# A graph network on one core: every fourth piece of the counts loaded plainly and turned on chip in the pass by source

## The chip, the cores and the metric

The kernel runs on one core of a Trainium2 chip. The metric is the device time of one execution in microseconds, the median of several runs.

## The reference, cut to what matters

Four layers of a graph network over 6250 nodes of 64 features and 206250 edges. Each layer sums node rows over the edges. The third one, in which the change lies, sums by source node, with weights of the degrees:

```python
def spmm(x):
    return jax.ops.segment_sum(vals[:, None] * x[col], row, num_segments=n)
h1 = embed + spmm(embed)
h2 = spmm(embed * embed)
return h1 @ W1.T + b1 + (h2 @ W2.T + b2)
```

The kernel folds the two dense products ahead of the sum, so that one sum over edges is left: a table of 64 columns, scaled by the root of the degree, is added up over the edges of each source node.

## The kernel before, in words

A first stage counts edges into a dense matrix `a_d` in HBM: 49 blocks of 128 target nodes, each with a line of 49 x 128 source nodes, in bf16. The layers' sums are then dense matrix products of a table of node rows with these counts. Five such passes follow each other (`RUN`): two over `a_d` by target, two over the weighted `w_d`, and the pass by source (`BY_SRC`), which needs the counts the other way around. A last stage works edge by edge.

A pass has 13 quads (four blocks of 128 result nodes, the last quad one block) of 7 pieces. A piece holds 7 x 4 blocks of 128x128 counts, 896 KB (the last quad's: one block instead of four). The pass by source has 91 pieces, numbered i = 7 x quad + j. Each is brought by one transposing DMA (L1862) into one of ten slots of the `arena`; slot i % 10 is loaded again when TensorE has used piece i - 10 (`piece_used`). Pieces 8 and 9 lie over the sorting buffers of the stage before and wait for the last sort (`placed`).

TensorE's step i: wait for the piece, `sum_counts` (7 matmuls of 512 columns with the high and middle parts of the table, L2645, and 7 with 64 columns of weights for the low part, L2652, into bank 1), and at j = 0 `turn_sums` of the quad before (L2617). The normalisation and dense products of a group of seven blocks (a "part") are spread over later steps by `part_steps`: two halves of a turn (L891), then a dense product (L921 in this pass; L929 and L930 for the part left over from the pass before). In the first quad the last part of the pass before is still to do: halves at steps 4 and 5, dense product at step 5; and piece 6 needs its table (`table_here`).

ScalarE at each quad copies the low sums out of bank 1 (`lay_lows`, L1963) and at some steps has a turned half to copy (L940). At j = 0 of a quad that follows the end of a part (quads 0, 2, 4, 6, 7, 9, 11) it takes the square root of the part's variances (`roots`, L1928): it waits for `root_in`, which VectorE signals after it has taken the turned sums (L2220) and gone through the normalisation (L2197 to L841). ScalarE, like the other engines, runs its program in order:

```python
for n in range(BACK_FROM, RUN_QUADS):
    for j in range(PIECES):
        part_steps(n * PIECES + j)
    lay_lows(n)
```

SyncE's queue issues the pass's loads in order, among them two stores of the sorted grid after the tenth load and, from the sixth quad on, the stores of finished tables (L1847).

Of the kernel before, what the change touches and what calls it, by code (L numbers as in the profile page):

```python
# [11 lines left out]
P = 128  # L12
# [52 lines left out]
QUAD = 4  # L65
QUADS = -(-BLOCKS // QUAD)
PIECE = 7
PIECES = BLOCKS // PIECE
STREAMS, PIECE_SLOTS, W_SLOTS = 7, 10, 4
PIECE_B = 2 * PIECE * QUAD * P  # L70
ACT_COUNTS = 4
TPB, RCH = 36, 14
BUCKETS = BLOCKS + 1
OWN_FROM = 6
# [3 lines left out]
SORTED = [b for b in range(BLOCKS) if b not in GATHERED]  # L78
# [43 lines left out]
def build(nc, x_in, src_in, dst_in, w_in, edges_in, halves_in, firsts_in, coarse_in, mats_in, rows_in, qb_in, e2b_in, out):  # L122
    from contextlib import ExitStack
    ctx = ExitStack()
    with ctx:
# [6 lines left out]
        sem = sems_of(ctx)  # L132
# [11 lines left out]
        a_d = dram("a_d", [BLOCKS, P, LINE], BF16)  # L144
# [14 lines left out]
        ident_b = sb("ident_b", [P, P], BF16)  # L159
# [11 lines left out]
        x = sb("x", [P, BLOCKS * D])  # L171
# [223 lines left out]
        def bank(k):  # L395
            return acc[:, k * BANK:(k + 1) * BANK]
# [40 lines left out]
        with scope:  # L437
            sem = sems_of(scope)
# [23 lines left out]
        with scope:  # L462
            sem = sems_of(scope)
            streamed = [sem(f"streamed{s}") for s in range(STREAMS)]
            act_counted, dve_counted = sem("act_counted"), sem("dve_counted")
            lows_laid = sem("lows_laid")
            counts_made, counts_summed = sem("counts_made"), sem("counts_summed")
            w2_cleared, w2_here, b2_here = sem("w2_cleared"), sem("w2_here"), sem("b2_here")
            ends_found, recs_shaped, recs_turned, recs_laid = (
                sem("ends_found"), sem("recs_shaped"), sem("recs_turned"), sem("recs_laid"))  # L470
            ends_fetched = [sem(f"ends_fetched{s}") for s in range(2)]
            pairs_made, hot_fields = sem("pairs_made"), sem("hot_fields")
            rows_kept = [sem(f"rows_kept{s}") for s in range(2)]
            fetch_known, low_paired, table3_stored = sem("fetch_known"), sem("low_paired"), sem("table3_stored")
            row_fetched = [sem(f"row_fetched{s}") for s in range(FETCH_SETS)]
            marked, base_summed, base_kept = sem("marked"), sem("base_summed"), sem("base_kept")
            ranked, placed, slots_kept, grid_turned, grid_laid = (
                sem("ranked"), sem("placed"), sem("slots_kept"), sem("grid_turned"), sem("grid_laid"))
            grid_stored = [sem(f"grid_stored{s}") for s in range(2)]
            row_here = [sem(f"row_here{s}") for s in range(ROWS_AHEAD)]  # L480
            row_marked, tgt_marked = sem("row_marked"), sem("tgt_marked")
            msg_high, msg_rest, msg_mid = sem("msg_high"), sem("msg_rest"), sem("msg_mid")
            group_summed, edge_block_taken = sem("group_summed"), sem("edge_block_taken")
            b2_ready = sem("b2_ready")
            piece_in = [sem(f"piece_in{s}") for s in range(PIECE_SLOTS)]
            piece_used = sem("piece_used")
            w_here = [sem(f"w_here{s}") for s in range(W_SLOTS)]
            sums_laid, sums_turned, sums_taken = sem("sums_laid"), sem("sums_turned"), sem("sums_taken")
            counts_read = sem("counts_read")
# [1236 lines left out]
        def cells_of(n):  # L1726
            g = COUNTED[n // QUADS].index(n % QUADS)
            return (first_cells, last_cells)[n // QUADS][:, g, :]

        def summed_lows(n):  # L1730

            return n < MEAN_FROM or n >= BACK_FROM
# [11 lines left out]
        def x3(layer):  # L1744
            return tab[:, layer % 2, :].bitcast(BF16).rearrange("p (b f) -> p b f", f=X3)
# [4 lines left out]
        def quad_blocks(g):  # L1750
            return min(QUAD, BLOCKS - g * QUAD)
# [25 lines left out]
        def sync_dense(sp):  # L1777
# [72 lines left out]
            for i in range(QUADS * PIECES):  # L1850
                g, j = divmod(i, PIECES)
                if j == 0 and g - 4 in PART_OF and PART_OF[g - 4] < TABLE_PARTS:
                    store_sources(PART_OF[g - 4])
                if i >= PIECE_SLOTS:
                    sp.wait_ge(piece_used, BACK_FROM * PIECES + i - PIECE_SLOTS + 1)
                elif i < 2 * W_SLOTS:
                    over_it = max(m for m in range(2 * QUADS * PIECES) if m % W_SLOTS == i // 2)
                    sp.wait_ge(piece_used, MEAN_FROM * PIECES + over_it + 1)
                else:
                    sp.wait_ge(placed, len(SORTED))  # L1860
                nb = quad_blocks(g)
                sp.dma_start_transpose(  # L1862
                    pieces[:, i % PIECE_SLOTS, 0:nb, :],
                    a_rows[j * PIECE * P:(j + 1) * PIECE * P, g * QUAD * P:(g * QUAD + nb) * P])\
                    .then_inc(piece_in[i % PIECE_SLOTS], 16)
                if i == PIECE_SLOTS - 1:
                    store_grid(len(SORTED) - 1)
            for j in range(2):
                sp.wait_ge(grid_stored[j], 32 * -(-(len(SORTED) - j) // 2))
# [54 lines left out]
        def scalar_dense(act):  # L1924
# [33 lines left out]
            def lay_lows(n):  # L1958
                cols = quad_blocks(n % QUADS) * P
                act.wait_ge(piece_used, PIECES * (n + 1))  # L1960
                if lows_no(n) >= 1:
                    act.wait_ge(sums_laid, n)
                nc.scalar.copy(lows_t(n)[:, 0:cols], bank(1)[:, 0:cols]).then_inc(lows_laid, 1)  # L1963
# [37 lines left out]
            def lay_grid(i):  # L2001
                act.wait_ge(grid_turned, i + 1)
                if i >= 2:
                    act.wait_ge(grid_stored[i % 2], 32 * (i // 2))
                nc.scalar.copy(grid_t(i)[0:2 * BUCKETS, :], bank(3)[0:2 * BUCKETS, 2 * P:3 * P]).then_inc(grid_laid, 1)

            def part_steps(step):
                over = part_before(step // PIECES)
                if step % PIECES == 0 and over is not None:
                    part_roots(*over)  # L2010
                if step in TURN_AT:
                    p, k, half = TURN_AT[step]
                    scalar_turn(act, LAYER[p], 2 * k + half, banks=1)
                if step in Q_AT:
                    part_q(*Q_AT[step])
# [34 lines left out]
            for n in range(MEAN_FROM, BACK_FROM):  # L2050
# [12 lines left out]
                keep_slots(i)  # L2063
                lay_sums(n)
            lay_grid(len(SORTED) - 1)
            for n in range(BACK_FROM, RUN_QUADS):
                for j in range(PIECES):
                    part_steps(n * PIECES + j)
                lay_lows(n)
            for j in range(PIECES):  # L2070
                part_steps(RUN_QUADS * PIECES + j)
# [466 lines left out]
        def tensor_dense_path(pe):  # L2538
# [82 lines left out]
            def part_steps(step):  # L2621
                if step in TURN_AT:
                    turn_half(*TURN_AT[step])
                if step in Q_AT:
                    part_q(*Q_AT[step])
                if step in DENSE_AT:
                    part_dense(*DENSE_AT[step])
# [9 lines left out]
            def sum_counts(n, j, piece, table):  # L2637

                nb = quad_blocks(n % QUADS)
                if j == 0:  # L2640
                    bank_free(n)
                table_here(n, j)
                for d in range(PIECE):
                    s = j * PIECE + d
                    mm(bank(6 + n % 2)[:, 0:nb * P], table[:, s, 0:2 * D], piece[:, 0:nb, d * P:(d + 1) * P],  # L2645
                       start=s == 0, stop=s == BLOCKS - 1)
                if j == 0 and lows_no(n) >= 1:
                    pe.wait_ge(lows_laid, lows_no(n))
                for d in range(PIECE):
                    s = j * PIECE + d  # L2650
                    half = slice(s % 2 * D, (s % 2 + 1) * D)
                    last = mm(bank(1)[half, 0:nb * P], table[:, s, 2 * D:], piece[:, 0:nb, d * P:(d + 1) * P],  # L2652
                              start=s < 2, stop=s >= BLOCKS - 2)
                last.then_inc(piece_used, 1)
# [29 lines left out]
            for n in range(MEAN_FROM, BACK_FROM):  # L2684
# [5 lines left out]
                for j in range(PIECES):  # L2690
# [17 lines left out]
                    if j == PIECES - 1:  # L2708
                        place(m + EARLY_SORTS)

            for n in range(BACK_FROM, RUN_QUADS):
                for j in range(PIECES):
                    i = (n - BACK_FROM) * PIECES + j
                    pe.wait_ge(piece_in[i % PIECE_SLOTS], 16 * (i // PIECE_SLOTS + 1))
                    sum_counts(n, j, pieces[:, i % PIECE_SLOTS, :, :], x3(4))
                    if j == 0:
                        turn_sums(n - 1)
                    if j == 0 and n == BACK_FROM:
                        turn_grid(len(SORTED) - 1)
                    part_steps(n * PIECES + j)  # L2720
            pe.wait_ge(grid_laid, len(SORTED))
            turn_sums(RUN_QUADS - 1)
            for j in range(PIECES):
# [178 lines left out]
```

## Time and profile before

| | |
|---|---|
| runs (three) | 3652.12 us median, 3647.21 to 3654.01 |
| the profiled execution's own time | 3634.88 us |
| its span | 3633.1 us |
| mean granted clock of TensorE | 0.954 |
| TensorE busy (matmuls) | 3208.8 us, 88% |
| VectorE, ScalarE, GpSimd busy | 69%, 40%, 28% |
| the pass by source | some 2262 (first load issued) to 2598 us |

The profile shows one execution. A granted clock of 1.00 is 2.4 GHz, 0.50 is 1.2 GHz. Matmul ends are modelled, so a matmul's own time is longer than its share of a stream: a stream is read from the starts of successive groups. Idle time stands in brackets ahead of an instruction, with what ended it.

### The profile page before, as it was taken

To read this page: it belongs to the slowest core of one execution; us is meant where nothing else is said; L and a number is where in the kernel's file an instruction comes from. 1 tells how busy PE (TensorE), PEld (TensorE's weight loads), DVE (VectorE), ACT (ScalarE), POOL (GpSimd) and SP (SyncE) were. 2 spreads that over 40 slices of the span, in tenths; PEclk is the share of its full clock that TensorE was granted. 3 is DMA by queue.
4 is the path that set the end of the run, shared out by engine and by line. 5 is a ranking of instruction groups with operands and counts; after the bars stand their busy time and mean duration, and the time that the engine had idled before them with its cause. 6 is when DMAs were issued, how large, how long until landed. Compare 5 with 4: busy or idle time off the path is not lost.

```text
span 3633.1 us, 103862 instructions
## 1 busy us (share of the span) xinstructions
PE 3208.8 (88%) x44902; PEld 2020.9 (56%) x44903; DVE 2520.8 (69%) x4309; ACT 1468.5 (40%) x3681; POOL 1023.8 (28%) x922
## 2 busy tenths in 40 slices
PE   3777777769999899999989999978799999999998
PEld 2666666654444444434344444433476777777776
DVE  5999999966465845566667777323476777777777
ACT  3888888856563313101000000000144444444444
POOL 6522222100001100000000000000177777777775
PEclk9999999979999899999999999999899999999999
DMA  3888888875889677999989998999855555555553
GB/s 109 332 340 343 350 344 341 338 315 216 304 284 334 214 264 258 403 399 386 404 333 400 380 364 303 245 250 245 217 153 156 161 151 149 163 156 155 157 156 84
DMA packets 594904, 967.82 MB, mean 266 GB/s; under 512 B 349608, under 2 KB 446312, under 8 KB 581944
## 3 DMA queue, kind: packets, MB, share of 16 engines
q1 hardware_dynamic: 562904, 910.73, 70.9%
q0 software_dynamic: 31712, 53.16, 6.7%
q8 instruction: 192, 3.15, 0.3%
q14 instruction: 96, 0.79, 0.1%
HBM read 643.87 MB, written 241.22 MB: 244 GB/s over the span
## 4 chain that ended last, share of the span: by engine, by line
PE 57%; DVE 26%; DMA 9%; POOL 3%; issue 2%; ACT 2%; DVEq 0%; ACTq 0%; POOLq 0%
PE acc L2697 10%; PE acc L2645 9%; PE acc L2773 8%; DVE hot_c L655 6%; PE acc L2744 5%; DVE hot_s L652 5%; PE acc L2652 5%; PE acc L2786 5%; DMA arena<-a_d 4%; DMA arena<-w_d 4%; PE acc L2758 3%; DVE hot_c L650 2%; PE acc L2770 2%; POOL fine L538 2%; PE acc L891 2%
## 5 line engine op out<-in xcount | busy, mean ns | idle before, releaser
L1919 POOL DMA_INDIRECT tab<-table_d,qT x735 | 752.7, 1024 | 1481.4 <-DMA table_d<-tab 1243.5
L2697 PE MATMUL acc<-arena,tab 128*64 128x512 f32 (+1 forms) x2548 | 619.5, 587 | 19.9 <-DMA arena<-w_d 18.1
L736 ACT CAST a_line<-acc 128x392 bf16<-128x392 f32 x784 | 468.9, 600 | 112.0 <-PE acc L791 104.2
L2645 PE MATMUL acc<-arena,tab 128*128 128x512 bf16 (+1 forms) x1911 | 455.4, 381 | 51.7 <-DMA arena<-a_d 47.9
L787 PE MATMUL acc<-hot_c,hot_s 64*128 64x100 bf16 x6272 | 394.2, 210 | 112.1 <-ACT w_line L736 111.8
L736 ACT COPY w_line<-acc 128x392 f32<-128x392 f32 x784 | 477.1, 612 | 0.0
L791 PE MATMUL acc<-hot_c,hot_s 64*128 64x50 bf16 x12544 | 392.2, 186 | 4.8 <-issue 4.8
L787 PEld LDWEIGHTS acc<-hot_c,hot_s 64*128 64x128 bf16 x6272 | 304.9, 95 | 162.6 <-ACT w_line L736 146.0
L2697 PEld LDWEIGHTS acc<-arena,tab 128*64 128x64 f32 x2548 | 193.9, 140 | 359.6 <-issue 310.2
L2470 DVE SCALAR_TENSOR_TENSOR arena<-acc,arena 128x512 f32<-128x512 f32 (+2 forms) x301 | 191.3, 636 | 281.6 <-ACT arena L2085 278.0
L791 PEld LDWEIGHTS acc<-hot_c,hot_s 64*128 64x128 bf16 x12544 | 353.3, 97 | 5.0 <-issue 5.0
L2645 PEld LDWEIGHTS acc<-arena,tab 128*128 128x128 bf16 x1911 | 169.3, 101 | 285.9 <-issue 75.6
L2773 PE MATMUL acc<-w_pair,arena 128*128 128x128 f32 x2156 | 327.0, 293 | 0.0
L2773 PEld LDWEIGHTS acc<-w_pair,arena 128*128 128x128 f32 x2156 | 268.9, 194 | 62.8 <-issue 58.4
L2078 ACT ACTIVATE arena<-acc 128x512 f32<-128x512 f32 (+2 forms) x301 | 166.2, 552 | 298.8 <-PE acc L2758 179.6
L554 POOL DMA_INDIRECT fetch<-halves_in,row_of x100 | 170.0, 1700 | 412.2 <-PE acc L757 362.1
L2652 PE MATMUL acc<-arena,tab 128*64 128x512 bf16 (+1 forms) x1911 | 277.8, 379 | 3.0 <-ACT pairs_d L1963 2.5
L655 DVE TENSOR_TENSOR hot_c<-hot_c,parts_w 128x2400 bf16<-128x2400 bf16 x196 | 274.5, 1401 | 0.0
L2085 ACT ACTIVATE arena<-acc 128x512 bf16<-128x512 f32 (+2 forms) x301 | 166.2, 552 | 224.3 <-PE acc L2773 224.3
L2786 PE MATMUL acc<-arena 128*128 128x192 bf16 x2156 | 233.4, 250 | 16.7 <-DVE arena L2478 16.7
L2744 PE MATMUL acc<-arena 128*64 128x512 bf16 (+2 forms) x1806 | 236.4, 370 | 6.9 <-DVE arena L2455 6.9
L652 DVE TENSOR_TENSOR hot_s<-iota_s,nums 128x2048 bf16<-128x2048 bf16 x196 | 238.7, 1218 | 0.0
(295 smaller groups left out, 4772.2 us busy)
## 6 DMA issues: line engine op xcount, KB each, us to landing
arena<-w_d SPq DMA_DIRECT2D x168, 1792.0 KB, 12.5
w_d<-w_line SPq DMA_DIRECT2D x49, 3136.0 KB, 14.0
arena<-a_d SPq DMA_DIRECT2D x168, 896.0 KB, 6.5
arena<-grid_d SPq DMA_DIRECT2D x168, 512.0 KB
a_d<-a_line SPq DMA_DIRECT2D x49, 1568.0 KB, 5.8
arena<-tgt_rows_d SPq DMA_DIRECT2D x84, 256.0 KB
tab<-table_d,qT POOLq DMA_INDIRECT x735
arena<-w_d SPq DMA_DIRECT2D x14, 448.0 KB, 3.9
```

The costliest lines, as they stand in the source:

```text
L652: v.tensor_tensor(paired(hot_s[:, at_hot, :, :]), ramp(iota_s[:, :], P), spread(low2, P), ALU.is_equal)
L655: v.tensor_tensor(products.rearrange("p (a k) n -> p a k n", k=3), ones_of.unsqueeze(2).to_broadcast([P, OCT, 3, CW]), parts.unsqueeze(2). ...
L736: ins = nc.scalar.copy(to[:, :, :, i * WG:(i + 1) * WG], of[:, :, m, 0:BLOCKS, :])
L787: mm(to[h], hot_s[rows_of, at, j, :], hot_c[rows_of, at, j:OCT + 3 * j + 1:OCT + 2 * j, :], start=k == 0, stop=True, skip_group_check=True)
L791: last = mm(to[h][:, CW:], hot_s[rows_of, at, j, :], hot_c[rows_of, at, OCT + 3 * j + part, :], start=False, stop=True, skip_group_check=True)
L1919: pool.indirect_dma_start(fetched3[:, a % FETCH_SETS, u, :], None, table3_d, bass.IndirectOffsetOnAxis(fetch_idx[:, at[0], at[1]:at[1] + 1 ...
L2645: mm(bank(6 + n % 2)[:, 0:nb * P], table[:, s, 0:2 * D], piece[:, 0:nb, d * P:(d + 1) * P], start=s == 0, stop=s == BLOCKS - 1)
L2652: last = mm(bank(1)[half, 0:nb * P], table[:, s, 2 * D:], piece[:, 0:nb, d * P:(d + 1) * P], start=s < 2, stop=s >= BLOCKS - 2)
L2697: last = mm(bank(6 + n % 2)[half, 0:nb * P], table[:, s * D:(s + 1) * D], w_pieces[:, i % W_SLOTS, 0:nb, d * P:(d + 1) * P], start=s < 2, ...
L2744: last = mm(z[h][:, 0:side * P], tgt3[:, b, part * D:(part + 1) * D], tgt[h], start=part == 0, stop=False, skip_group_check=True)
L2773: last = mm(bank(2 + m % 2)[:, j * P:(j + 1) * P], h_e[:, m % 2, j * P:(j + 1) * P], w2_pair[:, :], start=False, stop=True, skip_group_che ...
L2786: last = mm(bank(4 + b % 2)[:, 0:X3], tgt_hot[:, m % HOT_SETS, h * side + j, :], msg_e[:, m % MSG_SETS, 2 * j + h, :, :].rearrange("p k f ...
```

## The change

In the pass by source, pieces i with i % 4 == 3 (22 of the 91) are loaded as they lie, by a plain DMA, and turned on chip: for each of the seven d of such a piece TensorE multiplies its four 128x128 blocks, as stationary operands, by an identity into bank 2 or 3 (`turn_counts`), and ScalarE copies the bank to one of two places for turned pieces (`lay_turned`). The turns are put behind the sums of earlier pieces: parts 0 to 2 three pieces ahead, 3 and 4 two ahead, 5 and 6 one ahead (piece 3: parts 0 to 4 at step 1). Slots of loads go from ten to eight, and the room of the other two holds the turned pieces. A plain piece's slot is free when it has been turned, not when it has been summed. On ScalarE the copies of a step stand behind that step's `part_steps`.

```diff
+BACK_SLOTS, PLAIN_EVERY = 8, 4
...
+        PLAIN = [i for i in range(QUADS * PIECES) if i % PLAIN_EVERY == PLAIN_EVERY - 1]
+        TURNS_AT = {}
+        for u, i in enumerate(PLAIN):
+            for back, of in ((3, (0, 1, 2)), (2, (3, 4)), (1, (5, 6))):
+                TURNS_AT[i - back if i > back else 1] = TURNS_AT.get(i - back if i > back else 1, []) + [(u, d) for d in of]
...
+        def plain_counts(u):
+            return PLAIN_AT[:, PLAIN[u] % BACK_SLOTS, :].rearrange("p (b n) -> p b n", b=PIECE)
+
+        def turned_counts(u):
+            return pieces[:, BACK_SLOTS + u % 2, :, :]
...
-                if i >= PIECE_SLOTS:
-                    sp.wait_ge(piece_used, BACK_FROM * PIECES + i - PIECE_SLOTS + 1)
-                elif i < 2 * W_SLOTS:
+                if i >= BACK_SLOTS and i in PLAIN:
+                    sp.wait_ge(counts_turned, PIECE * (PLAIN.index(i - BACK_SLOTS) + 1))
+                elif i >= BACK_SLOTS:
+                    sp.wait_ge(piece_used, BACK_FROM * PIECES + i - BACK_SLOTS + 1)
+                else:
                     over_it = max(m for m in range(2 * QUADS * PIECES) if m % W_SLOTS == i // 2)
                     sp.wait_ge(piece_used, MEAN_FROM * PIECES + over_it + 1)
-                else:
-                    sp.wait_ge(placed, len(SORTED))
                 nb = quad_blocks(g)
+                if i in PLAIN:
+                    sp.dma_start(plain_counts(PLAIN.index(i))[:, :, 0:nb * P],
+                                 a_d[j * PIECE:(j + 1) * PIECE, :, g * QUAD * P:(g * QUAD + nb) * P]
+                                 .rearrange("b p n -> p b n")).then_inc(piece_in[i % BACK_SLOTS], 16)
+                    continue
                 sp.dma_start_transpose(
-                    pieces[:, i % PIECE_SLOTS, 0:nb, :],
+                    pieces[:, i % BACK_SLOTS, 0:nb, :],
...
-                if i == PIECE_SLOTS - 1:
+                if i == PIECE_SLOTS:
                     store_grid(len(SORTED) - 1)
...
+            act.wait_ge(placed, len(SORTED))
+
+            def lay_turned(u, d):
+                nb = quad_blocks(PLAIN[u] // PIECES)
+                act.wait_ge(counts_turned, u * PIECE + d + 1)
+                if u >= 2 and d == 0:
+                    act.wait_ge(piece_used, BACK_FROM * PIECES + PLAIN[u - 2] + 1)
+                nc.scalar.copy(turned_counts(u)[:, 0:nb, d * P:(d + 1) * P],
+                               bank(2 + (u * PIECE + d) % 2)[:, 0:nb * P].rearrange("p (t n) -> p t n", n=P))\
+                    .then_inc(counts_laid, 1)
+
             for n in range(BACK_FROM, RUN_QUADS):
                 for j in range(PIECES):
                     part_steps(n * PIECES + j)
+                    for u, d in TURNS_AT.get((n - BACK_FROM) * PIECES + j, []):
+                        lay_turned(u, d)
                 lay_lows(n)
...
+            def turn_counts(u, d):
+                x = u * PIECE + d
+                if d == 0:
+                    pe.wait_ge(piece_in[PLAIN[u] % BACK_SLOTS], 16 * (PLAIN[u] // BACK_SLOTS + 1))
+                if x == 0:
+                    pe.wait_ge(grid_laid, len(SORTED))
+                if x >= 2:
+                    pe.wait_ge(counts_laid, x - 1)
+                for t in range(quad_blocks(PLAIN[u] // PIECES)):
+                    last = mm(bank(2 + x % 2)[:, t * P:(t + 1) * P], plain_counts(u)[:, d, t * P:(t + 1) * P],
+                              ident_b[:, :], start=True, stop=True)
+                last.then_inc(counts_turned, 1)
+
             for n in range(BACK_FROM, RUN_QUADS):
                 for j in range(PIECES):
                     i = (n - BACK_FROM) * PIECES + j
-                    pe.wait_ge(piece_in[i % PIECE_SLOTS], 16 * (i // PIECE_SLOTS + 1))
-                    sum_counts(n, j, pieces[:, i % PIECE_SLOTS, :, :], x3(4))
+                    if i in PLAIN:
+                        pe.wait_ge(counts_laid, PIECE * (PLAIN.index(i) + 1))
+                        sum_counts(n, j, turned_counts(PLAIN.index(i)), x3(4))
+                    else:
+                        pe.wait_ge(piece_in[i % BACK_SLOTS], 16 * (i // BACK_SLOTS + 1))
+                        sum_counts(n, j, pieces[:, i % BACK_SLOTS, :, :], x3(4))
                     if j == 0:
                         turn_sums(n - 1)
                     if j == 0 and n == BACK_FROM:
                         turn_grid(len(SORTED) - 1)
                     part_steps(n * PIECES + j)
+                    for u, d in TURNS_AT.get(i, []):
+                        turn_counts(u, d)
```

## Rows read from the trace of the kernel before

**Rows 1.** The page: span, and busy time of each engine.

```profile
span 3633.1 us, 103862 instructions
PE 3208.8 (88%) x44902; PEld 2020.9 (56%) x44903; DVE 2520.8 (69%) x4309; ACT 1468.5 (40%) x3681; POOL 1023.8 (28%) x922
```

**Rows 2.** Windows: length, busy time of each engine, clock, DMA share, GB/s.

```profile
2000.00:2050.00 50.00, 49.01 (x272) 21.62 (x272) 33.12 (x47) 3.25 (x12) 0.00 (x0) 0.97 0.98 383
2350.00:2400.00 50.00, 40.37 (x234) 17.95 (x233) 14.33 (x39) 2.33 (x5) 0.00 (x0) 1.00 1.18 253
2300.00:2590.00 290.00, 242.59 (x1376) 107.32 (x1377) 81.64 (x222) 13.95 (x30) 0.00 (x0) 0.97 1.15 247
```

**Rows 3.** Timeline of SyncE's queue in the pass by source: start, length, what.

```profile
2262.53 37.43 SPq L1862 DMA_TRANSPOSE arena<-a_d  x10
...
2393.47 52.59 SPq L1862 DMA_TRANSPOSE arena<-a_d  x14
```

**Rows 4.** Groups by shape, 2300 to 2590 us: busy, mean ns, idle before them.

```profile
L2645 PE MATMUL acc<-arena,tab 128*128 128x512 bf16 x546 | 137.0, 393 | 47.3 <-DMA arena<-a_d 44.3 <-DVE r L2147 2.9
...
L2645 PEld LDWEIGHTS acc<-arena,tab 128*128 128x128 bf16 x560 | 49.6, 100 | 123.1 <-DMA arena<-a_d 65.2 <-issue 13.4
...
L1963 ACT COPY arena<-acc 128x512 f32<-128x512 f32 x12 | 7.0, 582 | 132.3 <-PE acc L2652 132.3
```

**Rows 5.** The chain of waits in order of time, 2220 to 2640 us.

```profile
2312.50 1.62 PE acc L2645 x7
2314.11 0.98 PE acc L2652 x7
...
2354.58 1.75 PE acc L921 x14
...
2401.32 3.17 PE acc L2645 x7
...
2506.59 2.98 PE acc L2645 x7
...
2568.52 3.17 PE acc L2645 x7
```

**Rows 6.** Timeline of SyncE's queue in the last pass by weights.

```profile
1990.26 34.84 SPq L1838 DMA_DIRECT2D arena<-w_d  x7
```

**Rows 7.** Timeline around the end of the pass by source.

```profile
2585.72 0.39 PEld L2645 LDWEIGHTS acc<-arena,tab 128*128 128x128 bf16 x7 [0.17 <-issue]
...
2618.84 1.49 PE L2744 MATMUL acc<-arena 128*64 128x512 bf16 x6 [6.88 <-DVE arena L2455]
```

**Rows 8.** Timeline around the start of the pass by source.

```profile
2252.35 1.65 PEld L2603 LDWEIGHTS acc<-arena 128*128 128x128 bf16 x36 [0.81 <-issue]
...
2268.78 2.96 PEld L2603 LDWEIGHTS acc<-arena 128*128 128x128 bf16 x36 [5.23 <-DVE arena L2348]
...
2278.72 1.69 PE L2645 MATMUL acc<-arena,tab 128*128 128x512 bf16 x7
...
2285.83 0.21 ACT L1928 ACTIVATE stat<-stat 128x7 f32<-128x7 f32 x1 [5.09 <-DVEq L814]
...
2288.23 1.16 PE L891 MATMUL acc<-ident,pairs_d 128*128 128x128 f32 x8 [1.65 <-DVEq L2206]
```

**Rows 9.** Groups of ScalarE by shape, 800 to 1400 us.

```profile
L1974 ACT CAST arena<-acc 128x384 bf16<-128x384 f32 x12 | 5.7, 472 | 35.5 <-PE acc L2584 35.5
```

**Rows 10.** Timeline, 2400 to 2450 us.

```profile
2401.32 3.17 PE L2645 MATMUL acc<-arena,tab 128*128 128x512 bf16 x7 [3.08 <-DMA arena<-a_d]
...
2425.90 1.69 PE L2645 MATMUL acc<-arena,tab 128*128 128x512 bf16 x7 [0.78 <-DMA arena<-a_d]
...
2428.50 1.10 PE L2617 MATMUL acc<-ident,arena 128*128 128x64 f32 x8
...
2435.36 0.21 ACT L1928 ACTIVATE stat<-stat 128x7 f32<-128x7 f32 x1 [9.62 <-DVEq L814]
```

**Rows 11.** Timeline of TensorE, 2286 to 2304 us.

```profile
2302.17 2.29 PE L2645 MATMUL acc<-arena,tab 128*128 128x512 bf16 x5 [2.88 <-DVE r L2147]
```

More of the change, by code:

```diff
@@ L465, in build @@
             act_counted, dve_counted = sem("act_counted"), sem("dve_counted")
+            counts_turned, counts_laid = sem("counts_turned"), sem("counts_laid")
             lows_laid = sem("lows_laid")
@@ L1728, in cells_of @@
             return (first_cells, last_cells)[n // QUADS][:, g, :]
+        PLAIN = [i for i in range(QUADS * PIECES) if i % PLAIN_EVERY == PLAIN_EVERY - 1]
[3 more added lines that the diff above has]
+                TURNS_AT[i - back if i > back else 1] = TURNS_AT.get(i - back if i > back else 1, []) + [(u, d) for d in of]
+        PLAIN_AT = pieces[:, 0:BACK_SLOTS, :, :].rearrange("p a t n -> p a (t n)")
+        def plain_counts(u):
+            return PLAIN_AT[:, PLAIN[u] % BACK_SLOTS, :].rearrange("p (b n) -> p b n", b=PIECE)
+        def turned_counts(u):
+            return pieces[:, BACK_SLOTS + u % 2, :, :]
         def summed_lows(n):
@@ L1853, in sync_dense @@
                     store_sources(PART_OF[g - 4])
-                if i >= PIECE_SLOTS:
-                    sp.wait_ge(piece_used, BACK_FROM * PIECES + i - PIECE_SLOTS + 1)
-                elif i < 2 * W_SLOTS:
+                if i >= BACK_SLOTS and i in PLAIN:
[3 more added lines that the diff above has]
+                else:
                     over_it = max(m for m in range(2 * QUADS * PIECES) if m % W_SLOTS == i // 2)
                     sp.wait_ge(piece_used, MEAN_FROM * PIECES + over_it + 1)
-                else:
-                    sp.wait_ge(placed, len(SORTED))
                 nb = quad_blocks(g)
+                if i in PLAIN:
[3 more added lines that the diff above has]
+                    continue
                 sp.dma_start_transpose(
-                    pieces[:, i % PIECE_SLOTS, 0:nb, :],
+                    pieces[:, i % BACK_SLOTS, 0:nb, :],
                     a_rows[j * PIECE * P:(j + 1) * PIECE * P, g * QUAD * P:(g * QUAD + nb) * P])\
-                    .then_inc(piece_in[i % PIECE_SLOTS], 16)
-                if i == PIECE_SLOTS - 1:
+                    .then_inc(piece_in[i % BACK_SLOTS], 16)
+                if i == PIECE_SLOTS:
                     store_grid(len(SORTED) - 1)
```

## The prediction, made before the changed kernel ran

> **What bounds the kernel now.** The first look is the page's list of engines: TensorE is busy for 88% of the span [rows 1], so an edit that adds matmuls is suspect anywhere but in a stage where TensorE waits. The stretch from 2300 to 2590 us, nearly all of the pass by source, is such a stage. There TensorE is busy 242.6 of 290 us, while the DMA share is 1.15 at only 247 GB/s; an earlier stretch with plain loads moves 383 GB/s at a share of 0.98 [rows 2]. SyncE's queue shows why: 14 transposing loads in 52.59 us, one after the other, 3.76 us for each piece of 896 KB [rows 3]. The stage's groups name the price: TensorE sits idle 44.3 us ahead of the first matmul of 44 pieces, until a transposed piece lands (65.2 us on the weight loads, which holds some 0.41 us of ordinary gap in each of 53 waits, so 43.5 us net) [rows 4]. When nothing is awaited, a piece costs 1.62 + 0.98 = 2.60 us [rows 5]. So the pass runs at the transposes' 3.76 us, and TensorE has about one microsecond in each piece to spare.
>
> **What leaves.** Of 91 pieces, 22 are now loaded plainly, 21 of them whole (the last seven pieces have one block instead of four). The nearest plain load is of 1792 KB, 7 in 34.84 us, so 4.98 us, or 2.5 us for 896 KB [rows 6]; its rows are longer than the changed kernel's. I take 2.5 us; the bounds are 2.4 us (383 GB/s) and 3.76 us, no better than a transpose. Four pieces then keep the DMA busy 3 x 3.76 + 2.5 = 13.8 us instead of 15.0. At any price in this range TensorE's four pieces take longer (below), so I let the DMA waits go entirely: 44.3 us, and three bursts at 3.0 to 3.2 us instead of 1.7 that followed the longest waits [rows 5], some 1.5 us each: **-48.8 us**. Lower bound: only the 1.2 us in 4 pieces, 20 x 1.2 = 24 us. The Trainium skill's page Advanced Engine Details and Errata (X-Bar Transpose) says that transposing DMAs on TRN2 are as fast as regular ones; this trace's 244 against 383 GB/s disagrees; by the skill's sentence the DMA would not be relieved at all.
>
> SyncE has eight slots instead of ten. Plain pieces free theirs when they are turned, up to three pieces early, and an engine that is ahead loses nothing by less lead; I cost it at nothing. Its cover is that TensorE is the slower side: if it weren't, each wait on a slot would reach TensorE. The last grid store moves one load back; VectorE wants it only two quads in. ScalarE's new wait for the last sort is met by the copies just ahead of it.
>
> **What comes: turning.** A plain piece needs 7 x 4 matmuls of 128x128 with a 128-column weight load. The nearest row has seven such in 0.39 us, 56 ns each [rows 7], so 28 x 56 = 1.57 us. Bounds: 46 ns (36 of 100 columns in 1.65 us) and 82 ns (the same 36 in 2.96 us, behind a wait) [rows 8]. The Trainium skill's page TensorE: Matmul & The Clock Gate (Back-to-back issue gap) gives about 81 ns for a stream of weight load and matmul at 128 columns, against 56 for one gap alone; by 81 ns the sum would be 14 us more. The seven in 0.39 us are the same pairing, so the row decides.
>
> **What comes: ordinary waits for ScalarE.** Two banks alternate, so the third turn waits for the first one's copy. A copy of 128x512 out of PSUM takes 0.58 us [rows 4], and the cast to bf16 costs no more (0.47 us for 384 columns) [rows 9]. Three pieces ahead, two turns take 0.45 us, the copy of the first ends at 0.22 + 0.58 + two hand-overs of 0.05 = 0.9 us: 0.45 us waited. One piece ahead, turns 5 and 6 are followed at once by the plain piece's sum, which wants both copies: 0.27 + 2 x 0.58 + 0.05 = 1.5 us, 1.05 waited. That is 1.5 us for each plain piece; a hand-over of 0.15 instead of 0.05 makes it some 0.4 more. Turns and waits of the 19 whole plain pieces from 11 to 83: 19 x (1.57 + 1.5) = 58.3, and 1.5 for what is left of piece 7 behind the start: **+59.8 us**.
>
> **What comes: the queue on ScalarE.** In program order the copies of a step stand behind that step's root. At the first step of six quads (pieces 14, 28, 42, 49, 63, 77) ScalarE waits for VectorE's normalisation, which begins only when TensorE has turned the sums. The trace has one: the sums' turn ends near 2429.5 (2428.50 + 1.04), the root at 2435.57, and ScalarE sits idle 9.62 us before it [rows 10]. Today nobody needs ScalarE then. In the changed kernel TensorE does, and is held for these 6.0 us:
> - steps 14 and 42 turn parts 5 and 6; both copies are there after 6.0 + 1.2 us, TensorE is done with the turns after 0.45: 6.8 us waited instead of 1.05, +5.7 each;
> - step 28 turns parts 0 to 2; the third waits until 6.65: 6.2 instead of 0.45, +5.7;
> - steps 49, 63 and 77 have one more sum of 2.6 us (at 50 also dense products of 1.75 [rows 5]) before TensorE needs a late copy: +2.2, +3.1, +3.6.
>
> Together **+26 us**. Behind a wait of 3.08 us one burst took 3.17 us instead of 1.69, as at 1.2 instead of 2.4 GHz [rows 10]; five waits here and one at the start are longer than that one, 1.5 us each: **+9 us**.
>
> **What comes: the start.** Piece 3 is turned already at step 1, whose sum ends when the next piece's begins, at 2278.7 [rows 8]. ScalarE stands in the two roots of the pass before, the second of which ends at 2286.04 [rows 8]. So the copy of part 0 ends at 2286.65, parts 2 to 4 are turned by 2288.1, and steps 2 (with parts 5 and 6 and their wait), 3 and 4 follow: 2288.1 + 2.6 + 1.5 + 2.6 + 2.6 = 2297.4 with hand-overs 2298. There stands the first half of the last block's turn, which runs at 2288.23 today [rows 8] and on which the table depends, for which TensorE waits until 2302.17 [rows 11]. With the 1.1 us of piece 7's first turns ahead of the second half that is **+11 us**. Nothing hides it: piece 6 needs that table. The small last plain piece adds some 1.5 us.
>
> **Sum.** -48.8 + 59.8 + 26 + 9 + 11 + 1.5 = +58.5 us. Behind the pass the edge stage waits for its last table as now (its first matmuls at 2618.84 [rows 7]) and is moved by the whole. Against the profiled execution of 3634.88 us that makes 3693; the median of the runs is 3652.12, 17 us above, so I say 3711.
>
> **The rivals.**
> - **TensorE's spare time takes the turns (faster).** Place: the waits behind each turn. If ScalarE answered at once, the sum would be -48.8 + 21 x 1.57 = -16, and with 3 for piece 3's own turns and waits in the start -13: 3639. It decides if TensorE's waits for ScalarE stay under some 0.7 us for each plain piece. For it speaks that ScalarE is busy only 14 of 290 us [rows 2]; against it, that being idle is not being free: it stands in a wait, in order. Chance 7%.
> - **The DMA keeps the pace (no change).** If a plain load took the 3.76 us of a transpose, a change without the waits would end where it began: 3655. The price matters only if the waits fail to come, so it has 4%. The Trainium skill's rule on equal speed, above, leads here.
> - **Ordinary waits, no queue behind roots (slower, less).** Without the 26 and 9 us, and 3 at the start: -48.8 + 59.8 + 3 + 1.5 = +15.5: 3668. It needs VectorE to reach the root sooner; the 6.0 us of its chain speak against it. Chance 10%.
> - **Dearer hand-overs and clock (slower, more).** Turns at 82 ns add 15, hand-overs of 0.15 us another 8, a few more bursts at the lower clock 10: 3744. TensorE would now wait twice in every four pieces, but the 0.4 to 1 us waits before the pieces of today left the clock at 1.00 [rows 2]. Chance 17%.
> - The forecast, 3711, has 62%.
>
> **Range and chances.** The forecast's own range is 3685 (a gain of 65.2 and cheaper roots) to 3735. Taking in the dear case and most of the lesser one gives 3668 to 3748. What a measurement can tell from no change is about 0.2%, 7 us: faster 7%, the same 4%, slower 89%.
>
> **What would show it.** Right: waits of TensorE for pieces from the DMA under 5 us; 595 turning matmuls of near 56 ns; waits for ScalarE of some 75 us in all, most of it in five or six of over 3 us, at the first steps of quads and each ending just behind a root; piece 6 near 2313; the edge stage's first matmul near 2677. Wrong: DMA waits still above 30 us (then the plain load is dear), turns and copies closely interleaved with no wait above 1 us (then it is the first rival), or a root that ends within 2 us of the sums' turn.

## The result and the profile after

The changed kernel takes 3709.02 us (median of six runs, 3699.6 to 3711.66) against 3649.16 for the kernel before: the ratio is 1.0149, interval 1.0134 to 1.0164, slower by some 49 to 60 us (the two medians alone give 1.0164). Its profiled execution takes 3709.09 us. The ratios here and below are of executions in the chip's usual state: one of the five with earlier turns, at 9650 us, is left out.

The stage's window after (length; busy time of TensorE, weight loads, VectorE, ScalarE, GpSimd; clock; DMA share; GB/s):

```profile
2300.00:2590.00 290.00, 243.50 (x1595) 119.67 (x1597) 69.35 (x186) 70.66 (x137) 0.00 (x0) 0.92 0.95 217
```

Beside the same window before [rows 2], the DMA share falls from 1.15 to 0.95 at fewer bytes per second, as it would where the DMA no longer paces the pass. ScalarE is busy five times as long, TensorE no longer, and its granted clock falls from 0.97 to 0.92. The groups of that pass (2300 to 2650 us; busy, mean ns, idle before them and why) say who paces it now:

```profile
L2678 PE MATMUL acc<-arena,tab 128*128 128x512 bf16 x560 | 143.8, 399 | 31.7 <-ACT arena L2093 29.8 <-DVE r L2180 1.9
...
L2093 ACT CAST arena<-acc 128x512 bf16<-128x512 f32 x139 | 75.5, 587 | 167.9 <-PE acc L2753 167.9
...
L2753 PE MATMUL acc<-ident_b,arena 128*128 128x128 bf16 x552 | 46.1, 225 | 23.6 <-ACT arena L2093 23.5
```

The 44.3 us of waits for the DMA [rows 4] are gone from the sums (L2678), so the DMA does not pace the pass; in their place TensorE waits for ScalarE's copies (L2093), ahead of sums and of turns (L2753). TensorE's timeline shows a plain piece's round without a root, of the turns of parts 0 to 2 until the plain piece is summed:

```profile
2332.87 0.62 PE L2753 MATMUL acc<-ident_b,arena 128*128 128x128 bf16 x8
2333.95 0.40 PE L2753 MATMUL acc<-ident_b,arena 128*128 128x128 bf16 x4 [0.46 <-ACT arena L2093]
2334.18 1.67 PE L2678 MATMUL acc<-arena,tab 128*128 128x512 bf16 x7
...
2336.77 0.62 PE L2753 MATMUL acc<-ident_b,arena 128*128 128x128 bf16 x8
2337.22 1.67 PE L2678 MATMUL acc<-arena,tab 128*128 128x512 bf16 x7
...
2339.81 0.62 PE L2753 MATMUL acc<-ident_b,arena 128*128 128x128 bf16 x8
2341.37 1.69 PE L2678 MATMUL acc<-arena,tab 128*128 128x512 bf16 x7 [0.94 <-ACT arena L2093]
```

Eight turning matmuls advance the stream by 0.45 us (2336.77 to 2337.22), 56 ns each. The third turn waits 0.46 us, the plain piece's sum 0.94 us. Then the first step of a quad behind a part's end (step 14), TensorE first:

```profile
2353.51 1.10 PE L2650 MATMUL acc<-ident,arena 128*128 128x64 f32 x8
2354.45 0.61 PE L2753 MATMUL acc<-ident_b,arena 128*128 128x128 bf16 x8
2361.69 3.17 PE L2678 MATMUL acc<-arena,tab 128*128 128x512 bf16 x7 [6.63 <-ACT arena L2093]
2364.79 1.67 PE L2685 MATMUL acc<-arena,tab 128*64 128x512 bf16 x7
2366.39 1.68 PE L2678 MATMUL acc<-arena,tab 128*128 128x512 bf16 x7
```

and ScalarE in the same stretch:

```profile
2351.86 0.60 ACT L1983 COPY arena<-acc 128x512 f32<-128x512 f32 x1
2360.47 0.21 ACT L1948 ACTIVATE stat<-stat 128x7 f32<-128x7 f32 x1 [8.01 <-DVEq L816]
2360.58 1.06 ACT L2093 CAST arena<-acc 128x512 bf16<-128x512 f32 x2
```

Parts 5 and 6 are turned by 2354.9. ScalarE does nothing until 2360.47, because the root stands first in its program and waits for VectorE; then come both copies, and TensorE goes on after 6.63 us. The next piece takes 4.70 us (2361.69 to 2366.39) instead of 2.60, at a granted clock of 0.53. The start, on TensorE, and at the end the edge stage's first matmul:

```profile
2277.98 3.04 PE L2678 MATMUL acc<-arena,tab 128*128 128x512 bf16 x7
...
2285.55 0.62 PE L2753 MATMUL acc<-ident_b,arena 128*128 128x128 bf16 x8 [0.64 <-DMA arena<-a_d]
2292.74 1.10 PE L2753 MATMUL acc<-ident_b,arena 128*128 128x128 bf16 x8 [6.58 <-ACT arena L2093]
...
2305.40 1.16 PE L893 MATMUL acc<-ident,pairs_d 128*128 128x128 f32 x8
...
2320.27 3.14 PE L2678 MATMUL acc<-arena,tab 128*128 128x512 bf16 x7 [1.92 <-DVE r L2180]
...
2688.75 1.49 PE L2796 MATMUL acc<-arena 128*64 128x512 bf16 x6 [6.87 <-DVE arena L2488]
```

and the start of piece 0 in the kernel before:

```profile
2271.76 3.14 PE L2645 MATMUL acc<-arena,tab 128*128 128x512 bf16 x7
```

Piece 3's third turn waits 6.58 us behind the two roots; the first half of the last part's turn (L893) runs 27.4 us after the start of piece 0 instead of 16.5, and piece 6 begins 42.3 us after it instead of 30.4 [rows 8, 11]. The pass as a whole, from piece 0 to the edge stage's first matmul, takes 410.8 us instead of 347.1 [rows 7]. Executions differ ahead of the pass (piece 0 begins between 2271.8 and 2286.6 us), so profiles are compared by this length below, runs by their ratio.

### The profile page after: what moved, and what is told of

Read it like the earlier page. It is cut to its first block, busy times and chain, and to the rows that moved or that the text cites. A ratio compares the mean times of both kernels' runs of the same rounds, so it can differ in the third digit from the quotient of the medians.

```text
span 3707.3 us, 105249 instructions
## 1 busy us (share of the span) xinstructions
PE 3263.0 (88%) x45497; PEld 2064.1 (56%) x45498; DVE 2520.4 (68%) x4309; ACT 1548.4 (42%) x3835; POOL 1027.7 (28%) x922
## 4 chain that ended last, share of the span: by engine, by line
PE 60%; DVE 26%; DMA 5%; POOL 4%; issue 3%; ACT 2%; DVEq 0%; ACTq 0%; POOLq 0%
PE acc L2730 10%; PE acc L2678 10%; PE acc L2825 7%; DVE hot_c L657 6%; PE acc L2685 6%; DVE hot_s L654 5%; PE acc L2796 5%; DMA arena<-w_d 4%; PE acc L2838 4%; PE acc L2810 3%; DVE hot_c L652 2%; PE acc L2822 2%; POOL fine L540 2%; PE acc L893 2%; PE acc L2650 2%
## 5 line engine op out<-in xcount | busy, mean ns | idle before, releaser
L2678 PE MATMUL acc<-arena,tab 128*128 128x512 bf16 (+1 forms) x1911 | 460.1, 383 | 38.8 <-ACT arena L2093 31.3
L2678 PEld LDWEIGHTS acc<-arena,tab 128*128 128x128 bf16 x1911 | 171.1, 102 | 258.4 <-issue 79.6
```

## The experiments

Ratios are to the kernel before on the same chip, with a 95% interval; the pass is that of the profile.

| run | ratio | interval | pass, us |
|---|---|---|---|
| the kernel before (first profile, second) | 1 | | 347.1, 352.1 |
| the changed kernel | 1.0149 | 1.0134 to 1.0164 | 410.8 |
| roots later | 1.0078 | 1.0060 to 1.0096 | 372.9 |
| plain from piece 7 | 1.0147 | 1.0128 to 1.0165 | 404.9 |
| earlier turns | 1.0040 | 1.0022 to 1.0057 | 367.1 |
| turned, not copied | 0.9960 | 0.9947 to 0.9972 | 348.0 |
| plain, not turned | 0.9961 | 0.9942 to 0.9980 | 330.0 |
| eight slots alone | 1.0003 | 0.9990 to 1.0016 | 346.5 |
| three mends | 1.0008 | 0.9996 to 1.0021 | 360.6 |
| three mends, every eighth piece | 1.0018 | 1.0005 to 1.0031 | 364.5 |
| mends from piece 11 | 0.9989 | 0.9978 to 0.9999 | 354.0 |
| mends from piece 11, loads ahead (first profile, second) | 0.9966 | 0.9953 to 0.9979 | 345.5, 345.1 |

**Theory:** TensorE waits for copies that stand in ScalarE's queue, behind roots most of all. **Rivals:** the turns themselves, the plain loads or the eight slots cost the time.

### Where the loss does not lie

Eight slots, with `PLAIN = []`.

> The changed kernel with no plain piece: all 91 by transposing DMAs through eight slots instead of ten, the grid's store one load later. My theory (the lead costs nothing): 3649, as before, within 5 us. Rival (the loss is the shorter lead): 10 us or more slower.

Measured: 1.0003, and the pass 346.5. The shorter lead costs nothing as long as all pieces are transposed.

Plain loads summed as they lie: no turn, no copy.

```diff
-                    for u, d in TURNS_AT.get((n - BACK_FROM) * PIECES + j, []):
-                        lay_turned(u, d)
...
-                    if i in PLAIN:
-                        pe.wait_ge(counts_laid, PIECE * (PLAIN.index(i) + 1))
-                        sum_counts(n, j, turned_counts(PLAIN.index(i)), x3(4))
...
-                    for u, d in TURNS_AT.get(i, []):
-                        turn_counts(u, d)
```

> Plain loads as in the changed kernel, but nothing is turned: TensorE sums the plain pieces as they lie (this leaves out the turning of every fourth piece). It prices the DMA side alone, against the kernel before at 3649. If a plain piece takes 2.5 us of the DMA (my theory): 20 x 1.26 us less, some 3625. If it takes as long as a transpose (the rule on equal speed): 3649. If the DMA did not pace the pass at all: 3600, the 48.8 us of waits.

Measured: 0.9961, 14 us less, and the pass 16.5 us shorter than that of eight slots alone on the same chip; faster, by 14 to 16.5 of the 25 us that I expected. From piece 16 to piece 84 a piece takes 3.52 us (239.4 / 68) instead of 3.74 (254.4 / 68 in the run with eight slots), so four pieces 14.08 instead of 14.96. If the three transposes among them keep their pace, a plain piece costs the DMA 3.74 - 0.88 = 2.86 us, not 2.5; that is an estimate.

All turning matmuls, but no copy and no wait for one: the plain pieces are summed as they lie.

```diff
-                if x >= 2:
-                    pe.wait_ge(counts_laid, x - 1)
...
-                    for u, d in TURNS_AT.get((n - BACK_FROM) * PIECES + j, []):
-                        lay_turned(u, d)
...
```

> Plain loads and all turning matmuls as in the changed kernel, but ScalarE copies nothing and TensorE never waits for it; the plain pieces are summed as they lie (this leaves out the copies of the turned pieces and their use). It prices the turning matmuls alone. My theory (56 ns each, 33 us, in the place of 48.8 us of waits): some 3633 us. Rival (turns at 82 ns): 3649 or more. If it came near 3709, the loss would lie in the turns and not in waits for ScalarE.

Measured: 0.9960, as expected, and the pass 348.0. By the ratios the 33 us of turns cost nothing beside plain loads alone (0.9961). By the profiles they do not fit in whole: the pass is 18.0 us longer than without turns (this profile is of an execution 8 us above its median). The turns add 33 us, but TensorE's waits for the DMA fall only from 31.4 to 18.2 us; those left stand ahead of turns whose plain piece has not landed yet. From 2290 to 2590 us (total, times, longest):

```profile
PE acc L2747 <- DMA arena<-a_d: 15.8, 9, 3.7
```

Against the changed kernel's 410.8 us the copies and the waits for them are worth 62.8 us of its pass, net of these waits.

### What the waits are worth

Roots at the end of step 2.

```diff
-                if step % PIECES == 0 and over is not None:
+                if step % PIECES == 0 and over is not None and not late_root(step // PIECES):
                     part_roots(*over)
...
+                    if j == 2 and late_root(n):
+                        part_roots(*part_before(n))
```

> The changed kernel, but ScalarE takes a part's root at the end of step 2 of a quad instead of ahead of the copies of step 0, so no copy of a turned piece stands behind it (the first quad's two roots stay where they are). My theory (the copies queue behind the root, 26 us and 8 us of half-clock bursts after those waits): some 3675 us against the changed kernel's 3709; waits of TensorE for ScalarE of over 2 us are gone except one at the start, those of 0.94 and 0.46 us stay. Rival (the turns and hand-overs themselves are dear, the roots only happen to stand there): above 3700.

Measured: 1.0078, 26 us less than the changed kernel by the ratios, 37.9 by the pass. TensorE's timeline, at the same step 14:

```profile
2354.82 0.61 PE L2758 MATMUL acc<-ident_b,arena 128*128 128x128 bf16 x8
2356.37 1.69 PE L2683 MATMUL acc<-arena,tab 128*128 128x512 bf16 x7 [0.94 <-ACT arena L2096]
2357.99 1.05 PE L2690 MATMUL acc<-arena,tab 128*64 128x512 bf16 x7
2358.97 1.68 PE L2683 MATMUL acc<-arena,tab 128*128 128x512 bf16 x7
```

The 6.63 us have become 0.94, and the piece behind it takes 2.60 us, at a granted clock of 1.00. The root ran at once when its turn came (ScalarE's timeline of the same run):

```profile
2362.00 1.66 ACT L2096 CAST arena<-acc 128x512 bf16<-128x512 f32 x3 [5.68 <-PE acc L2758]
2363.56 0.21 ACT L1948 ACTIVATE stat<-stat 128x7 f32<-128x7 f32 x1
```

Only the wait at the start is left above 2 us: the theory holds, the rival that the roots merely stand there falls.

Plain pieces from piece 7.

```diff
-        PLAIN = [i for i in range(QUADS * PIECES) if i % PLAIN_EVERY == PLAIN_EVERY - 1]
+        PLAIN = [i for i in range(BACK_SLOTS - 1, QUADS * PIECES) if i % PLAIN_EVERY == PLAIN_EVERY - 1]
...
```

> The changed kernel, but piece 3 is loaded by a transposing DMA, so plain pieces begin with piece 7 and nothing is turned at steps 1 and 2. My theory (the turns of piece 3 wait for the roots of the pass before and delay the last table by 11 us, all of it on the path): some 3698 us, piece 6 begins some 21 us after the last of the transposed records' use as in the kernel before (about 30.5 us after piece 0). Rival (the wait for the last table is covered by pieces still to be loaded): 3709, no change.

Measured: 1.0147, no difference that the runs can tell; the profile's pass is 5.9 us shorter, not 11. Piece 6 begins 37.3 us after piece 0: the wait behind the roots is gone, but now TensorE waits 5.17 us at step 4 until piece 7, wanted there for its first turn, has landed. About half of the 11.9 us that the start was to give back went into that new wait.

Turns one step earlier, spread over four.

```diff
-            for back, of in ((3, (0, 1, 2)), (2, (3, 4)), (1, (5, 6))):
+            for back, of in ((5, (0,)), (4, (1, 2)), (3, (3, 4)), (2, (5, 6))):
```

> The changed kernel, but each plain piece is turned one step earlier and spread over four steps (part 0 five pieces ahead, 1 and 2 four, 3 and 4 three, 5 and 6 two ahead), so that no turn and no sum follows the copy it wants at once; roots and piece 3 as in the changed kernel. My theory (ordinary waits cost 1.4 us for each plain piece): 19 x 1.4 = 27 us less, and about half of the wait behind each root less: 3670 us; the waits of 0.94 and 0.46 us are gone. Rival (all of the loss stands behind the roots): above 3690.

Measured: 1.0040, 40 us less by the ratios, 43.7 by the pass, as expected. No wait of 0.94 or 0.46 us is left; those behind roots are 1.9 to 3.65 us, since TensorE has a sum to do before it needs the late copy.

### A version that is faster

All three edits together, for every fourth and for every eighth piece.

> The changed kernel with all three: roots at the end of step 2, plain pieces from piece 7, turns spread over four earlier steps. My theory: nearly all waits for ScalarE go and what is left is -48.8 + 20 x 1.57 + a few us: some 3635 us, faster than the kernel before by 14 us, unless the DMA (13.8 us for four pieces) paces it, at 3625 at best. Rival (a hand-over on chip costs more than its waits show): 3649 or more.

> As the three mends, but only every eighth piece is loaded plainly (11 of 91). TensorE has room for these turns, so the DMA paces the pass: 11 x 1.26 = 14 us less than before, 3636 us, if a plain piece takes 2.5 us of the DMA; 3649 if it takes as long as a transpose.

Both missed: 1.0008 and 1.0018. The waits for ScalarE are gone, but waits for plain pieces have come, 30.6 and 43.0 us in all. The first of them, on TensorE in the run with every fourth piece:

```profile
2293.69 1.05 PE L2690 MATMUL acc<-arena,tab 128*64 128x512 bf16 x7
2308.92 0.61 PE L2758 MATMUL acc<-ident_b,arena 128*128 128x128 bf16 x4 [14.17 <-DMA arena<-a_d]
2309.32 3.19 PE L2683 MATMUL acc<-arena,tab 128*128 128x512 bf16 x7
```

Piece 7 is turned five steps ahead, at step 2, but its load stands behind those of pieces 3 to 6. With every eighth piece the wait comes back at later plain pieces, up to 7.01 us. A piece that is turned five steps ahead is wanted that much earlier, so the lead that costs nothing where all pieces are transposed seems to count here; no run varied the slots under early turns. So the loads were put ahead instead:

```diff
+            in_turn = [i for n in range(QUADS * PIECES) if n not in PLAIN
+                       for i in ([n + 3, n] if n + 3 in PLAIN else [n])]
-            for i in range(QUADS * PIECES):
...
+            for i in in_turn:
```

with plain pieces from piece 11, and the same without the new order:

> Roots at the end of step 2 and turns over four earlier steps, as in the three mends, but plain pieces begin with piece 11 and each plain load is put in SyncE's queue three places earlier, ahead of the transposes that it stood behind. My theory (the mends lost their gain to a new wait: a piece that is turned five steps ahead is wanted before it has landed): no DMA wait of over 3 us is left; from piece 0 to the edge stage's first matmul 347 - 20 to 347 - 14, 327 to 333 us (before: 347); the time 0.4 to 0.6% under the kernel before. Rival (the DMA cannot bring more than it does once turns run beside it): 345 us or more, no faster than before.

> The same without the new place in the queue: roots at the end of step 2, turns over four earlier steps, plain pieces from piece 11. My theory: the 14 us wait for piece 7 at step 2 is gone (no turn before step 6), the waits of 2 to 4 us for later plain pieces stay: 338 to 350 us from piece 0 to the edge stage, about the kernel before's time. If the queue's order did not matter, it would equal the run with loads ahead.

Measured: 0.9966 with the loads ahead (0.9953 to 0.9979, faster by 12 us), 0.9989 without. On one chip the new order is worth 8.5 us of the pass; without it, waits of 5.28, 3.68, 2.85 us and less for plain pieces remain, 20.3 us in all. The fast version's window:

```profile
2300.00:2590.00 290.00, 269.56 (x1890) 136.22 (x1890) 83.55 (x225) 83.32 (x163) 0.00 (x0) 0.99 1.14 254
```

TensorE is busy 269.6 us at a clock of 0.99, the DMA is back at 1.14, and no wait for the DMA is over 3 us, as expected. But its pass, 345.5 us, was only 1.5 us shorter than in the first profile of before, where I had expected 14 to 20; that is the length that the rival gave (the DMA cannot bring more beside the turns), though the ratio shows a gain. So both were run once more on one chip:

> The kernel before once more, on the same chip as the next run, for a profile of its own there. If the pass by source takes 345 to 349 us from piece 0 to the edge stage's first matmul (347 in the first profile), the 12 us by which the run with loads ahead was faster lie partly outside the pass; if it takes 355 us or more here, the pass itself differs from chip to chip, and only profiles of one chip can be compared.

> The run with loads ahead once more, on the same chip. My theory: its pass is 10 to 16 us shorter than that of the kernel before on this chip. Rival (the gain is outside the pass): within 4 us of it.

There the kernel before takes 352.1 us for the pass, between the two marks set for it, at 3.82 us a piece from piece 16 to 84 instead of 3.74, and the version with loads ahead 345.1: 7.0 us less, of spans that differ by 11.4 (3649.0 and 3637.6). That lies between theory and rival. The gain is in the pass for the most part, but it is half of what I expected; of the other 4.4 us, 2.0 lie ahead of the pass and 2.4 behind it, where profiles of one program differ as much. A piece takes 3.67 us in both profiles with loads ahead, against 3.52 without turns; what sets the difference stays open.

## Why the prediction was right, and which sizes were off

| step | predicted | shown |
|---|---|---|
| waits for the DMA | 44.3 us gone, under 5 left | 0.6 us left |
| a plain load on the DMA | 2.5 us (2.4 to 3.76) | 2.86 us, estimated from the run without turns |
| eight slots | nothing | 1.0003, where the DMA paces |
| a turning matmul | 56 ns | 56 ns |
| ordinary waits | 0.45 and 1.05 us | 0.46 and 0.94 us |
| waits behind roots, steps 14, 28, 42 | 6.8, 6.2, 6.8 us | 6.63, 6.05, 6.54 us |
| more wait by the roots of steps 49, 63, 77 | 2.2, 3.1, 3.6 us | 1.5, 3.0, 3.3 us |
| roots and their half-clock bursts in all | 26 + 5 x 1.5 = 33.5 us | 37.9 us by the pass of roots later, 26 by the ratios |
| piece 6 later by | 11 us | 11.9 us |
| the pass | +58.5 us | +63.7 and +58.7 us, by the two profiles of before |
| all waits for ScalarE | some 75 us | 61.9 us (31.3 for sums, 30.6 for turns) |

The mechanism was the forecast's: TensorE is held by copies that stand behind a root in ScalarE's program. The first rival (turns fit into TensorE's spare time) is what the run without copies does: 0.9960. It decides as the text said, by the waits for each plain piece, which are 1.40 us and not 0.7. The second (the DMA keeps the pace) fell with the waits for the DMA, the third (no queue behind roots) with the waits behind them; of the fourth, dearer bursts came true, by some 4 us.

Three sizes were off. The bursts behind long waits cost more than the 1.5 us taken: the piece at 2361.69 lost 2.1 us, those behind the waits of 6.05 and 6.54 us lost 2.4 and 2.3, since the 64-column matmuls that follow ran at the lower clock too. The total of waits stated as a sign (75 us) does not follow from the terms: 19 x 1.5 = 28.5 us, 26 more behind roots and some 9 at the start make 64, and 61.9 were found. And the plain load is dearer by some 0.36 us; it did not matter here, as TensorE was the slower side, but it took a third of the gain in the run without turns. That the time came within 2 us of the 3711 forecast is in part luck: runs of the changed kernel lie up to 12 us apart, and the ratio gives +54 us where the sum has +58.5 and the profiles +63.7 and +58.7.

The prediction took its price of a plain load from pieces of 1792 KB. The kernel before also loads these counts plainly in pieces of 896 KB, in its first two passes, and there TensorE goes from piece 16 to piece 84 in 206.0 us, 3.03 a piece, without a wait for the DMA. So that trace already bounds such a load at 3.03 us, under the 3.76 us of the second rival; its rows are longer than the changed kernel's.

The Trainium skill's page Advanced Engine Details and Errata (X-Bar Transpose) puts transposing and regular DMAs on a par; 3.74 against 2.86 us for the same 896 KB disagrees. The Trainium skill's page TensorE: Matmul & The Clock Gate (Back-to-back issue gap) gives about 81 ns at 128 columns for a stream with weight loads; the 56 ns of these turns, each with a weight load, are its figure for one gap alone.

## What to carry to other kernels

Spare busy time is not spare time: an engine that is 5% busy can be unable to answer for 6 us, because it stands in order at a wait. Before work is handed to it, read what its program waits for at that point, and put the new work ahead of that wait or the wait later. When work is moved earlier to hide a hand-over, the load that feeds it has to move ahead in its queue as well, or the wait only changes its name.

## What the runs showed of the hardware

SyncE's queue in the changed kernel (start, length, what):

```profile
2332.97 10.97 SPq L1882 DMA_TRANSPOSE arena<-a_d  x3
2343.99 0.58 SPq L1878 DMA_DIRECT2D arena<-a_d  x1
```

Here a plain load holds the queue for 0.58 us, a transposing one for 3.66 (10.97 / 3), so behind transposes a plain load's turn comes late even where its slot is free. The transposes' own pace differed between two executions of the kernel before, 3.74 and 3.82 us a piece: 5 us in a pass, as much as some of the effects looked for here.
